# The loop over the turns written out in full, every wait on a constant

### What does this kernel compute?

```python
mod = (_silu(c) @ wmod).reshape(c.shape[0], 6, 1, -1)
h = _layernorm(x) * (1 + ca) + sa
x = x + ga * guided_differences(h, guides)            # "new" in the kernel
h = _layernorm(x) * (1 + cb) + sb
for l in range(2):                                     # each layer of the second part
    q, k, v = split(shift_token(h) @ wqkv[l])          # "proj": q, k are normed and turned
    h = h + local_attention(q, k, v) @ wo[l]           # "a"
    t = layernorm(shift_token(h)) * ln_g[l] + ln_b[l]
    a, g = split(t @ w1[l] + b1[l])
    h = h + (a * gelu(g)) @ w2[l] + b2[l]              # "ff"
x = x + gb * h                                         # "store"
```

### Which lines change?

Python writes out all turns from -1 to 4 on all engines and on the DMA queue. ORDER now lists the steps of each turn (six lists for an engine, each step with its slot in front), in the order in which the old lists gave them. The banks are dealt out over the steps that exist, straight through all turns. All counts and slices are Python integers. In slot 0 of a turn PE's mix step gets a wait on the projections of the slot before it, as the other slots had.

```diff
 def steps(text):
 
-    return [tuple(int(word) if word.isdigit() else word for word in name.split(".")) for name in text.split()]
-
-
+    found = []
+    for word in text.split():
+        slot, name = word.split(":")
+        found.append((int(slot), tuple(int(part) if part.isdigit() else part for part in name.split("."))))
+    return found
 
...
 ORDER = {
-    "pe": [*2 * [steps("""
-        a.turn.0 a.turn.1 ff.stats a.score.0 a.score.1 a.flip.0 a.mix.0 ff.norm a.out.0 a.flip.1 ff.up.0
-        ff.up.1 ff.up.2 ff.down a.mix.1 a.turn.2 a.out.1 a.turn.3 proj.tile.0.0 a.score.2 proj.tile.0.1
...
+    "pe": [
+        steps("""
+        3:new.turn 3:new.dots 3:new.mix 3:new.sum 3:new.stream"""),
+        steps("""
+        2:proj.tile.0.0 2:proj.tile.0.1 2:proj.tile.0.2 2:proj.tile.1.0 2:proj.tile.1.1 2:new.turn
+        2:proj.tile.1.2 2:proj.tile.2.0 2:proj.tile.2.1 2:new.dots 2:new.mix 2:proj.tile.2.2 2:proj.tile.3.0
+        2:proj.tile.3.1 2:new.sum 2:proj.tile.3.2 2:new.stream 3:a.turn.0 3:a.turn.1 3:a.score.0 3:proj.tile.0.0
+        3:proj.tile.0.1 3:proj.tile.0.2 3:a.score.1 3:proj.tile.1.0 3:proj.tile.1.1 3:new.turn 3:proj.tile.1.2
+        3:a.flip.0 3:proj.tile.2.0 3:proj.tile.2.1 3:a.mix.0 3:new.dots 3:a.flip.1 3:a.mix.1 3:a.out.0 3:a.out.1
+        3:a.turn.2 3:a.turn.3 3:a.score.2 3:a.score.3 3:a.flip.2 3:new.mix 3:proj.tile.2.2 3:a.mix.2
+        3:proj.tile.3.0 3:a.flip.3 3:proj.tile.3.1 3:a.mix.3 3:a.out.2 3:new.sum 3:a.out.3 3:proj.tile.3.2
+        3:a.project 3:new.stream"""),
+        steps("""
...
@@ -108,7 +370,7 @@
 
 def runs(i, slot, step, turns):
 
-    return not isinstance(i, int) or 0 <= unit_of(i, slot, step[0]) < turns
+    return 0 <= unit_of(i, slot, step[0]) < turns
 
 
 class BankTurns:
@@ -119,42 +381,22 @@
 
 
     def __init__(self, turns):
-        self.turns = turns
-        self.bank = {}
+        self.place = {}
         place = 0
-        self.steps = []
-        for slot in range(4):
-            for step in ORDER["pe"][slot]:
+        for i in range(-1, turns + 1):
+            for slot, step in ORDER["pe"][i + 1]:
                 for n in range(BANKS_OF.get(step[:2], 0) if step[0] != "a" else 0):
-                    self.bank[(slot, step, n)] = place % DENSE_BANKS
-                    self.steps.append((slot, step, n))
+                    self.place[(i, slot, step, n)] = (place % DENSE_BANKS, place // DENSE_BANKS)
                     place += 1
 
-    def before(self, i, key):
-
-        count = 0
-        for other in self.steps:
-            if other == key:
-                break
-            if self.bank[other] == self.bank[key] and runs(i, other[0], other[1], self.turns):
-                count += 1
-        return count
-
-    def whole(self, i, bank):
-        return sum(self.bank[k] == bank and runs(i, k[0], k[1], self.turns) for k in self.steps)
-
     def of(self, i, slot, step, n=0):
-        key = (slot, step, n)
-        bank = self.bank[key]
-        full = self.whole(None, bank)
-        if isinstance(i, int):
-            return bank, sum(self.whole(j, bank) for j in range(-1, i)) + self.before(i, key)
-        return bank, i * full + (self.whole(-1, bank) + self.whole(0, bank) - full + self.before(None, key))
+
+        return self.place[(i, slot, step, n)]
 
 
 def past(count):
 
-    return not isinstance(count, int) or count > 0
+    return count > 0
 
 
 def adaln_block(nc, x, traj, wqkv, q_scale, k_scale, wo, ln_g, ln_b, w1, b1, w2, b2, c, wmod,
@@ -333,21 +575,11 @@
         def empty(i, slot, step, n=0):
             return emptied[bank_turns.of(i, slot, step, n)[0]]
 
-        def every_turn(eng, name, take, after_first=None):
-
-            def turn(i):
-                for slot in range(4):
-                    for step in ORDER[name][slot]:
-                        if runs(i, slot, step, turns):
-                            take(i, slot, step)
-            turn(-1)
-            turn(0)
-            if after_first:
-                after_first()
-            with eng.Fori(1, turns - 1) as i:
-                turn(i)
-            turn(turns - 1)
-            turn(turns)
+        def every_turn(eng, name, take):
+
+            for i in range(-1, turns + 1):
+                for slot, step in ORDER[name][i + 1]:
+                    take(i, slot, step)
 
         def rot(layer, t, which):
...
@@ -407,7 +639,7 @@
 
                 sp.wait_ge(*read_at(i, slot, (STORE, "turn")))
                 at = (i - 1) * 4 + 2 * s
-                seqs = out[bass.ds(at, 2)] if not isinstance(i, int) else out[at:at + 2]
...
             def turn(i, last):
@@ -421,7 +653,7 @@
                         sp.wait_ge(x_used[s], i + 1)
                         load_x(i + 1, s)
             turn(0, False)
-            with sp.Fori(1, turns - 1) as i:
+            for i in range(1, turns - 1):
                 turn(i, False)
             turn(turns - 1, True)
             turn(turns, True)
@@ -520,8 +752,7 @@
                         if m == 0:
 
 
-                            if slot:
-                                pe.wait_ge(*read_at(i, slot - 1, (PROJ, "tile", t, 2)))
+                            pe.wait_ge(*read_at(i if slot else i - 1, (slot - 1) % 4, (PROJ, "tile", t, 2)))
                         for hh in range(4):
                             head = 2 * hh + m
                             for w in range(2):
@@ -642,7 +873,7 @@
                 t, m = step[2:]
                 if t == 0 and m == 0:
                     pe.wait_ge(qkv_lo, before + 1)
-                    if isinstance(i, int) and i == 0 and slot == 2:
+                    if i == 0 and slot == 2:
                         pe.wait_ge(weights_ready, 2)
                         pe.wait_ge(setup_dve, 4)
                         pe.wait_ge(wo_in, 16 * 3 * DEPTH)
@@ -671,11 +902,7 @@
                     to = bank(i, slot, step)
                     done(turn_four(to, lambda k: hn[:, k * P:(k + 1) * P]), i, slot, step)
 
-            def after_first():
-                for t in range(TILES):
-                    pe.wait_ge(*read_at(0, 3, (PROJ, "tile", t, 2)))
-
-            every_turn(pe, "pe", take, after_first)
+            every_turn(pe, "pe", take)
```

More of the change, by code:

```diff
@@ L38, in steps @@
 def steps(text):
-    return [tuple(int(word) if word.isdigit() else word for word in name.split(".")) for name in text.split()]
-ORDER = {
-    "pe": [*2 * [steps("""
-        a.turn.0 a.turn.1 ff.stats a.score.0 a.score.1 a.flip.0 a.mix.0 ff.norm a.out.0 a.flip.1 ff.up.0
-        ff.up.1 ff.up.2 ff.down a.mix.1 a.turn.2 a.out.1 a.turn.3 proj.tile.0.0 a.score.2 proj.tile.0.1
[L49 to L86, removed]
@@ L364, in of_seq @@
             at = unit * 4 + 2 * s + b
-            return mod[:, row, at:at + 1] if isinstance(unit, int) else mod[:, row, bass.ds(at, 1)]
+            return mod[:, row, at:at + 1]
         block = ctx.enter_context(nc.Block())
@@ L373, in load_x @@
                 at = unit * 4 + 2 * s
-                seqs = x[bass.ds(at, 2)] if not isinstance(unit, int) else x[at:at + 2]
+                seqs = x[at:at + 2]
                 sp.dma_start(x_in[s][:, :, :], seqs.rearrange("b (t p) d -> p (b t) d", p=P)).then_inc(x_loaded[s], 16)
@@ L409, in store_result @@
                 at = (i - 1) * 4 + 2 * s
-                seqs = out[bass.ds(at, 2)] if not isinstance(i, int) else out[at:at + 2]
+                seqs = out[at:at + 2]
                 sp.dma_start(seqs.rearrange("b (t p) d -> p (b t) d", p=P), result).then_inc(stored, 16)
@@ L740, in feed_forward @@
                     act.wait_ge(attended, att_upto)
-                    act.wait_ge(qkv_lo, min(proj(i, slot)[1] + slot // 2, 4 * turns) if isinstance(i, int)
-                                else proj(i, slot)[1] + slot // 2)
+                    act.wait_ge(qkv_lo, min(proj(i, slot)[1] + slot // 2, 4 * turns))
                     shift(y_t[stream(slot)], ff_shifted)
@@ L819, in projections @@
                         act.wait_ge(*read_at(i, 2, (NEW, "stream")))
-                    elif isinstance(i, int) and i == 0:
+                    elif i == 0:
                         act.wait_ge(*read_at(-1, 3, (NEW, "stream")))
@@ L1005, in feed_forward @@
                     dve.wait_ge(ff_rooted, before + 1)
-                    dve.wait_ge(stored, 16 * (max(store(i, slot), store(i, 2)) + 1) if isinstance(i, int)
-                                else 16 * (store(i, max(slot, 2)) + 1))
+                    dve.wait_ge(stored, 16 * (max(store(i, slot), store(i, 2)) + 1))
                     src = bank(i, slot, (FF, "stats"))
@@ L1104, in new_unit @@
                         at = unit * 4 + 2 * s + j // 2
-                        gate = gate_a[:, at, :] if isinstance(i, int) else \
-                            gate_a[:, bass.ds(at, 1), :].rearrange("p o d -> p (o d)")
+                        gate = gate_a[:, at, :]
                         src = bank(i, slot, (NEW, "sum"), m)
@@ L1166, in take @@
                     new_unit(i, slot, step)
```

(2 more changed lines are left out.)

289 lines of the change are left out of this document (added).

### Where does the old version spend its time?

One profiled execution on the slowest core, in us unless ns is written; L12 is line 12 of the kernel. 1 busy time (PEld: TensorE's weight loads), 2 busy tenths in 40 slices (PEclk: granted clock), 3 DMA queues, 4 the chain that ended last, 5 costly groups with the idle time before them and its releaser, 6 DMA issues.

```text
span 998.0 us, 19976 instructions
## 1 busy us (share of the span) xinstructions
PE 794.4 (80%) x7119; PEld 563.6 (56%) x7151; DVE 674.9 (68%) x1588; ACT 652.6 (65%) x1539; POOL 568.1 (57%) x324
## 2 busy tenths in 40 slices
PE   4355886979789797888889797888889887979875
PEld 3233664656566565565566565665566555656553
DVE  4565875675896874584897776575896765766542
ACT  0242765767676775676786876676786766868662
POOL 2046754483963762393984773393983763675600
PEclk9766799999989998999999999999999998999996
DMA  6000000000000000000000000000000000000000
GB/s 199 0 1 0 11 2 12 1 2 2 1 2 2 22 2 25 1 2 1 2 2 1 23 2 22 2 2 1 2 1 6 7 2 11 1 2 2 2 1 21
DMA packets 12286, 9.95 MB, mean 10 GB/s; under 512 B 1040, under 2 KB 11288, under 8 KB 12184
## 3 DMA queue, kind: packets, MB, share of 16 engines
q1 hardware_dynamic: 12184, 8.64, 2.9%
HBM read 6.54 MB, written 2.10 MB: 9 GB/s over the span
## 4 chain that ended last, share of the span: by engine, by line
PE 37%; DVE 18%; issue 17%; ACT 15%; POOL 12%; DMA 1%; SPq 0%; ACTq 0%; DVEq 0%; POOLq 0%
PE pair L439 7%; ACT probs L714 7%; PE dense L576 4%; PE mixed L470 3%; POOL qk L1246 3%; PE dense L539 3%; POOL root L1206 3%; POOL h_lo L1222 3%; DVE q_norm L1150 3%; DVE space L1145 3%; PE dense L541 3%; PE dense L540 3%; PE dense L654 2%; DVE neg_max L964 2%; DVE space L1143 2%
## 5 line engine op out<-in xcount | busy, mean ns | idle before, releaser
L1246 POOL TENSOR_TENSOR qk<-space 128x512 f32<-128x512 f32 x128 | 197.4, 1555 | 33.7 <-DVE q_norm L1150 29.1
L1206 POOL TENSOR_TENSOR root<-power,minus_half 128x32 f32<-128x32 f32 x32 | 173.8, 5432 | 0.0
L714 ACT ACTIVATE probs<-pair,neg_max 128x128 f32<-128x128 f32 x512 | 138.6, 387 | 20.6 <-DVE neg_max L964 20.3
L1145 DVE TENSOR_TENSOR space<-dense,tables 128x512 f32<-128x512 f32 x128 | 87.3, 682 | 57.6 <-ACT space L836 54.5
L654 PE MATMUL dense<-wq_hi,h_hi 128*128 128x512 f32 x192 | 94.4, 491 | 23.7 <-POOL h_lo L1235 12.4
L832 ACT ACTIVATE squares<-dense 128x512 f32<-128x512 f32 x128 | 77.4, 605 | 40.0 <-PE dense L656 39.0
L1243 POOL TENSOR_TENSOR space<-space,tables 128x512 f32<-128x512 f32 x64 | 86.1, 1346 | 27.9 <-ACT space L836 27.9
L964 DVE TENSOR_REDUCE neg_max<-pair 128x4 f32<-128x512 f32 x128 | 82.0, 682 | 25.9 <-PE pair L502 25.9
L439 PE MATMUL pair<-eye_s,probs 128*128 128x128 f32 x512 | 79.3, 289 | 25.1 <-ACT probs L714 25.1
L1235 POOL TENSOR_TENSOR h_lo<-shifted,h_hi 128x512 fp32r<-128x512 f32 x16 | 20.2, 1265 | 129.3 <-DVE h_hi L1132 129.3
L944 DVE TENSOR_TENSOR qk<-qk,root 128x2048 f32<-128x2048 f32 x32 | 83.8, 2618 | 4.4 <-POOL root L1206 4.4
(11 more groups left out here) (164 smaller groups left out, 1867.6 us busy)
## 6 DMA issues: line engine op xcount, KB each, us to landing
x_in<-n_L_attn_embeddings_dram SPq DMA_DIRECT2D x8, 256.0 KB, 3.3
out_dram<-hn SPq DMA_DIRECT2D x8, 256.0 KB, 2.4
qk<-in_L_ffn_wqkv_dram SPq DMA_DIRECT2D x1, 1536.0 KB, 6.3
qk<-in_L_ffn_w_dram SPq DMA_DIRECT2D x1, 682.0 KB, 7.7
wo_s<-in_L_ffn_wo_dram SPq DMA_DIRECT2D x2, 256.0 KB
o_t<-in_L_wmod_dram SPq DMA_DIRECT2D x1, 384.0 KB, 3.3
probs<-const_rotary_dram SPq DMA_DIRECT2D x1, 256.0 KB, 3.6
band_s<-const_band_dram SPq DMA_DIRECT2D x1, 256.0 KB, 7.9
```

The costliest lines, as they stand in the source:

```text
L714: last = act.activation(probs[:, ring, hh, :], banks[m][:, hh * P:(hh + 1) * P], ACT.Exp, bias=neg_max[:, ring, hh:hh + 1], scale=1.0)
L1145: dve.tensor_tensor(turned_s[:, t % 2, m, :].rearrange("p (h a b) -> p h a b", h=HEADS, a=2), halves[:, :, ::-1, :], rot(layer, t, 2 * m + 1),
L1206: return pool.tensor_tensor(to, of, minus_half[:, 0:of.shape[-1]], ALU.pow)
L1246: pool.tensor_tensor(qk[s][:, t, m * INNER:(m + 1) * INNER], turned_c[:, t % 2, m, :], turned_s[:, t % 2, m, :], ALU.add).then_inc(added, 1)
```

### How fast was the old version?

| | |
|---|---|
| Median of 3 runs | 1000.94 us (999.84 to 1001.75) |
| The profiled execution's own time | 999.81 us |
| Its span | 998.0 us, 19976 instructions |
| PE busy | 794.4 us (80%) |
| DVE busy | 674.9 us (68%) |
| ACT busy | 652.6 us (65%) |
| POOL busy | 568.1 us (57%) |
| The chain that ended last | PE 37%, DVE 18%, issue 17%, ACT 15%, POOL 12% |
| DMA of instructions (q8 and q14) | 102 packets, 1.32 MB |

### What was expected?

It took the work as a chain through all engines, PE busy 80% and no engine full. Savings of 5.6 (jump) + 1.5 (register waits) + 2 (loop entry) = 9.1 us gave 991.8 us, within 986 to 997.

### What happened to the run time?

Change in run time: -1.6%.

The kernel after the change takes 985.04 us (median of 4 runs, 983.9 to 986.75) where the kernel before takes 1001.35 us (median of 4 runs, 999.84 to 1003.6): the ratio is 0.9837 with a 95% interval of 0.981 to 0.9863, or 16.3 us less. The forecast was 991.8 us within 986 to 997.

A forecast was written before the change was run, and what follows sets the result against it.

The forecast's parts named there:

- the direction: Whole kernel: faster by over 0.2% at chance 0.92, within 0.2% at 0.04, slower at 0.04.
- The jump back: Turn 1 to turn 2, y_t add to h_lo: 19.8 us against 14.2 us at a plain boundary; 5.6 us saved.
- The way to the other side: Longer code fetched late on an engine at each boundary; two more 5.6 us stalls, 1003 us; slower given 0.04.
- The loop's entry: Entering turn 1: 8.1 us of "issue" against the jump's 17.6 us, in proportion 2.6 us, of which 2 us taken.
- Counts from a register: Turn with the jump: of 3.9 us extra lying elsewhere, 1.5 us saved as waits no longer need a register.
- The banks: Even rotation of three dense banks: moves a wait by under a microsecond at a boundary; counted as nothing.

### Why the forecast had the direction and missed the size

**Main cause.** The loop's end. The whole change brings 16.3 us. Writing the loop out and leaving the PSUM banks dealt as before takes the kernel from 1001.2 to 987.4 us (ratio 0.9886, 0.9843 to 0.9929), so that most of the gain is the loop's. The largest single piece is the jump back from turn 1 to turn 2: from the add into y_t to the root of the next normalisation it took 12.09 us before and takes 6.27 us after. Dealing the banks evenly with the loop kept brings 4.6 us (ratio 0.9954).

**The jump back, forecast at 5.6 us: right.** It measured 5.8 us. PE stood idle for 3.37 us for which no engine is named, its branch back took 3.51 us, and then it ran 16 transposes in 3.67 us instead of 1.91 us, at a granted clock of 0.50, 1.2 GHz. With the loop written out on PE alone 4.0 of the 5.8 us came back, with the clock at full speed; the other 1.8 us need ScalarE's jump gone too. Why a jump costs so much was not forecast. It is not the jump as such: an empty loop of two passes, put at that place in plain code, cost 0.5 us. And it is not the counts from a register at the start of the body, since the loop's entry has the same ones and cost nothing. What is left is the distance, and the instruction packets fit it: six move within 381 to 389 us, around the jump back; none does over the same boundary with the loop written out or with the empty loop; and with PE alone written out the two of queue q8 are gone while four of q14 stay. No run moved the jump's target alone. The Trainium skill, "Runtime: NRT & Kernel Launch", section "Instruction fetch mechanics", says that fetching ahead is sequential and that a taken branch out of the pages held has to fetch its target by DMA before it goes on; by that rule the loop costs a stop at each far jump and none at its entry, and the traces agree.

**The way to the other side, longer code that is fetched late at each boundary, with 1003 us: it did not come.** Written out, the boundary takes 6.27 us, as the one between turns 2 and 3 did before (6.37 us, 607.58 to 613.95), and the longer program moved 91 instruction packets where there were 102.

**The loop's entry, forecast at 2 us: wrong.** The step was to take 8.1 us of "issue" that the chain shows at the loop's entry and 17.6 us at the jump, and to scale the jump's 5.6 us by their ratio. That "issue" was POOL waiting, in front of its own root, while the other engines did their usual work at the usual pace; the chain of the kernel after runs through these engines at the same place and has no such piece. From the attention add to the next root it took 7.2 us at the entry before (153.54 to 160.72) and 7.1 us after (149.34 to 156.46): 0.1 us.

**Counts from a register, forecast at 1.5 us: mis-sized.** The step was to take 1.5 us out of 3.9 us by which the turn with the jump is longer than the next one beyond the jump itself; but both turns are passes of the loop and both pay for the counts, so that difference cannot show them. It is a delay of turn 1 alone (the meeting below): the same stretch took 56.8 us there and 52.9 us in turn 2. The counts cost about 3.6 us over the two passes, an estimate from pieces of the traces. A stretch of turn 2 without a jump, between its last two attention adds, took 59.7 us with the loop and 58.6 us written out, the same stretch of turn 1 took 59.8 and 58.7 us, and the other slots add some 0.2 to 0.4 us each. That it is the counts is argued, since nothing else is known to differ in such a stretch; no run changed them alone.

**The banks, counted as nothing: wrong.** I looked at the boundaries of full turns only. The gain lies in turn 0, where many steps don't exist and the fixed round then gives the same bank to neighbours. There a product waited for DVE to read a projection out, and 2.3 us on the chain have gone. Before the last feed-forward the transposes of a row block no longer wait for the store's read, with 0.37 us idle where there were 0.87 us. Dealing the banks evenly with the loop kept took the kernel from 1001.2 to 996.4 us, a ratio of 0.9954 (0.993 to 0.9979); the whole change less the loop's part is 0.5% too. This price holds for the kernel with its meetings (next paragraph): with POOL made to wait in both kernels, the stretch of turn 0 in question takes 92.14 us with the old dealing and 91.38 us with the even one, in one profiled execution each, or 0.8 us less.

**The rest of turn 1: a meeting of DVE and POOL that I had not seen.** Four normalisations on DVE took 4.25 us in turn 1 because POOL's products started among them; after the change they take 1.11 us there, but 3.15 us in turn 2. With POOL made to wait for them the kernel before takes 993.1 us and the kernel after 982.7 us. So about 10.5 of the 16.3 us are there without any meeting, with some 5 us to either side by the intervals. The pieces found (5.8 + 3.6 + 2.3 + 0.5 = 12.2 us, or about 10.7 us with 0.8 us for turn 0) are within that. The other 4 to 6 us are put down to meetings fewer or shorter; that is argued and not shown, since in the kernel after the wait brings 2.3 us, with overlapping intervals. Which meetings happen looks like a matter of phase: the kernel before, the kernel after, and that with only the loop written out have them in different turns. How often each kernel has one was seen in a single profiled execution each, so this share stays open by a few us. PE's clock moves the pieces too: in turns 3 and 4, where neither kernel loops or has a meeting, they differ by -2.1 and 1.7 us, each time with the lower granted clock on the longer side.

The second, third and fourth of these normalisations in turn 1 each ended within 0.1 us behind the end of one of POOL's products. The Trainium skill, "SBUF — State Buffer", section "Who interferes with whom", says that a DVE instruction in its two-port mode, which the form used here can enter, contends with POOL for a shared pair of ports, and that whoever issues first holds it for the whole instruction. The three normalisations behind POOL's products agree. POOL's inverse root does not: with it running since 261.06, four normalisations took 1.11 us from 265.35, their plain time. The measurement decides.

The range, 986 to 997, was too narrow for a sum of which only one term was read from a direct pair of rows. The direction was more than luck, as the jump's term was right in size and place; that the sum came within 7 us owes something to luck, since 2 us for the entry stood for nothing and partly made up for the banks and the counts.

### What carries over to other kernels?

A hardware loop over a long body cost 5.8 us on its one pass back here, at a point where the chain of engines is tight. To find such a cost, compare the same two instructions across the jump and across a plain boundary. Look for what the loop forced on the rest too, here the counts and a round of buffers that had to close in each turn, and check such a round in the partial turns. Before pricing a piece of "issue", check that the chain at that place runs through the engine that shows it.

### What was not expected of the hardware?

- Going back over a body of one turn cost 3.37 us of idle on PE (its branch took 3.51 us) and 1.56 us on ScalarE; going back over a single wait cost 0.28 us on PE.
- The clock added to the pause: behind it 16 transposes at 0.50 took 3.67 us instead of 1.91 us.
- DVE's fp32 normalisation from SBUF to SBUF (4 of 128x128) takes 1.1 us alone or beside POOL's power function, and 2.1 to 4.3 us beside POOL's products of 128x512. In turn 1 a lag of 0.8 us decided between them, and the stretch around it took 56.8 us instead of 52.5 us.
